# Expert stage on sorted token-expert pairs instead of all experts for all tokens

## What was changed

The routing is worked out on the chip, ahead of attention: the rank of each of the 4096 (token, expert) pairs within its expert is found by products with a triangular and a ones matrix, each expert's pairs are padded to a multiple of 128, and each pair's row number is scattered into a list in DRAM (32 indirect transfers of 128 words). There are J = 39 tiles of 128 slots, each of one expert. After the "e" updates, ScalarE writes all normalised rows to DRAM. For each tile GpSimd gathers 128 rows (128 KB), VectorE copies that expert's weights (two pieces of 768 columns) into fixed buffers, reading at an address from a register, the four products are done on 128 columns each, and GpSimd scatters the 128 result rows to the DRAM tensor y_d, one row per pair. When all have landed, two rows per token are read back (4 MB in all), weighed by the pair's weight and added to X. The host's arrays stay the same. Helpers unchanged: mm2 is a plain matmul; link, steps and after order VectorE's own instructions.

```diff
+K2 = 2
+PC = K2 * NT
+J = (K2 * T + E * (P - 1)) // P
+WE = 768
+XR, YR, WR, LAG = 8, 4, 3, 7
...
+    list_d = nc.dram_tensor("list_d", (P * J, 1), U32)
+    xn_d = nc.dram_tensor("xn_d", (T, C), F32)
+    y_d = nc.dram_tensor("y_d", (K2 * T + P * J, C), F32)
...
+        R1 = sb("R1", [P, E, WE], F32, moe)
+        xn = sb("xn", [P, NT, C], F32, moe)
+        W1 = [sb(f"W1{i}", [P, WE], F32, moe) for i in range(WR)]
+        W2 = [sb(f"W2{i}", [P, WE], F32, moe) for i in range(WR)]
+        XG = [sb(f"XG{i}", [P, C], F32, moe) for i in range(XR)]
+        XT = [sb(f"XT{i}", [P, CC, P], F32, moe) for i in range(2)]
+        UT = [sb(f"UT{i}", [P, P], F32, moe) for i in range(2)]
+        GE = [sb(f"GE{i}", [P, 2, QB], F32, moe) for i in range(2)]
+        Z = [sb(f"Z{i}", [P, P], F32, moe) for i in range(2)]
+        YS = [sb(f"YS{i}", [P, C], F32, moe) for i in range(YR)]
+        Y0 = sb("Y0", [P, NT, C], F32, moe)
+        sb("to_KB0", [P, 3072], F32, moe)
+        R2 = sb("R2", [P, E, WE], F32, moe)
+        YC = [Y0, attn]
...
+                    for c in range(CC):
+                        for s in range(2):
+                            at = c * P + s * RK
+                            sp.dma_start(R1[:, :, at:at + RK], w1a[c]).then_inc(moe_w_in, 16)
                     for e in range(E):
-                        half = slice(RK * (e % 2), RK * (e % 2) + RK)
-                        sp.dma_start(w1b[half, e // 2, :], a["w1b"][e][half, :]).then_inc(moe_w_in, 16)
-                    sp.dma_start(w2a[:, :, :, :], a["w2a"].rearrange("(f p) e r -> p f e r", p=P)).then_inc(moe_w_in, 16)
-                    sp.dma_start(w2b[:, :, :], a["w2b"].rearrange("(a p) c -> p a c", p=P)).then_inc(moe_w_in, 16)
-                    load_routes(0)
+                        for s in range(2):
+                            sp.dma_start(R1[RK * s:RK * s + RK, e, C:C + QB],
+                                         a["w1b"][e][RK * (e % 2):RK * (e % 2) + RK, s * QB:s * QB + QB]).then_inc(moe_w_in, 16)
+                    for f in range(NF):
+                        sp.dma_start(R2[:, :, f * RK:f * RK + RK], w2a[f]).then_inc(moe_w_in, 16)
+                    for s in range(2):
+                        sp.dma_start(R2[RK * s:RK * s + RK, :, QB:QB + C], w2b).then_inc(moe_w_in, 16)
+                if i == NQ - 1:
+                    sp.wait_ge(listed, 16 * PC)
+                    sp.dma_start(slot_row[:, :], list_d.rearrange("(p j) o -> p (j o)", p=P)).then_inc(list_in, 16)
...
+            for b in range(NQ):
+                for k in range(K2):
+                    sp.dma_start(YC[k][:, TOKB[b], :],
+                                 y_d[k * T:k * T + T].rearrange("(p j) c -> p j c", p=P)[:, TOKB[b], :]).then_inc(y_in[b], 16)
+            for b in range(NQ):
+                sp.wait_ge(summed, b * 4 + 4)
+                sp.dma_start(out.rearrange("(j p) c -> p j c", p=P)[:, TOKB[b], :], X[:, TOKB[b], :]).then_inc(y_out, 16)
...
+            pool.wait_ge(spare_out, 16)
+            pool.wait_ge(place_ready, 1)
+            for c in range(PC):
+                pool.indirect_dma_start(out=list_d[:, :], out_offset=bass.IndirectOffsetOnAxis(ap=place_u[:, c:c + 1], axis=0),
+                                        in_=row_of[:, c:c + 1], in_offset=None).then_inc(listed, 16)
...
+            def gather_rows(j):
+                if j >= XR:
+                    pool.wait_ge(x_tr, j - XR + 1)
+                pool.indirect_dma_start(out=XG[j % XR][:, :], out_offset=None, in_=xn_d[:, :],
+                                        in_offset=bass.IndirectOffsetOnAxis(ap=slot_tok[:, j:j + 1], axis=0)).then_inc(gathered[j % XR], 16)
+            def scatter_rows(j):
+                pool.wait_ge(ys_ready, j + 1)
+                pool.indirect_dma_start(out=y_d[:, :], out_offset=bass.IndirectOffsetOnAxis(ap=slot_row[:, j:j + 1], axis=0),
+                                        in_=YS[j % YR][:, :], in_offset=None).then_inc(y_sc[j % YR], 16)
+            pool.wait_ge(list_in, 16)
+            pool.wait_ge(tok_ready, 1)
+            pool.wait_ge(xn_out, 16 * NQ)
+            for j in range(J + LAG):
+                if j < J:
+                    gather_rows(j)
+                if j >= LAG:
+                    scatter_rows(j - LAG)
...
+            def normal_rows(t):
+                act.wait_ge(scaled["f"], t // 4 + 1)
+                act.activation(xn[:, t, :], X[:, t, :], ACT.Identity, scale=rs["f"][:, t:t + 1], bias=nm["f"][:, t:t + 1]).then_inc(xn_ready, 1)
...
+            def keep_xT(j):
+                act.wait_ge(x_tr, j + 1)
+                if j >= 2:
+                    act.wait_ge(s1_mm, j - 1)
+                act.activation(XT[j % 2][:, :, :].rearrange("p c t -> p (c t)"), sc_ps[0][:, 0:C], ACT.Copy).then_inc(xt_ready, 1)
+            def gelu(j):
+                act.wait_ge(s2_mm, j + 1)
+                if j >= 2:
+                    act.wait_ge(s3_mm, j - 1)
+                act.activation(GE[j % 2][:, :, :], mx_ps[j % 2][:, :, :], ACT.Gelu).then_inc(gelu_done, 1)
+            for j in range(-3, J):
+                if j + 3 < J:
+                    keep_xT(j + 3)
+                if 0 <= j + 1 < J:
+                    gelu(j + 1)
...
+            v.wait_ge(updated["b"], NT)
+            v.wait_ge(pairs_in, 32)
+            v.wait_ge(rows_made, 3)
+            v.tensor_copy(idx_f[:, :], idx_in[:, :]).then_inc(idx_ready, 1)
+            v.wait_ge(sides_mm, 1)
+            v.tensor_tensor(out=hot_e, in0=sc_ps[0][:, 0:PC].unsqueeze(1).to_broadcast([P, E, PC]),
+                            in1=count_to[:, 0:E].unsqueeze(2).to_broadcast([P, E, PC]), op=ALU.is_equal).then_inc(hot_e_ready, 1)
+            v.tensor_scalar(pair_w[:, :], sc_ps[0][:, PC:2 * PC], gates[:, 3:4], None, ALU.mult)
+            v.wait_ge(ranks_mm, 1)
+            link(v.tensor_tensor_scan(attn[:, 1, :], ones[:, 0:1].to_broadcast([P, C]), sc_ps[1][:, C:2 * C], 0.0, ALU.mult, ALU.add))
+            link(v.tensor_copy(of_e[:, :], run[:, :, PC - 1]))
...
+            link(v.tensor_tensor(out=pos, in0=pos, in1=hot_e, op=ALU.mult))
+            link(v.tensor_reduce(slot_f, pos.rearrange("p e c -> p c e"), AX, ALU.add))
+            link(v.tensor_copy(slot_i[:, :], slot_f))
+            v.tensor_scalar(slot_lo[:, :], slot_i[:, :], P - 1, None, ALU.bitwise_and)
+            link(v.tensor_scalar(slot_hi[:, :], slot_i[:, :], P.bit_length() - 1, None, ALU.arith_shift_right))
+            v.scalar_tensor_tensor(out=place_u[:, :], in0=slot_lo[:, :], scalar=float(J), in1=slot_hi[:, :], op0=ALU.mult, op1=ALU.add).then_inc(place_ready, 1)
...
+            link(v.tensor_scalar(tile_w[:, :], tile_e, float(E - 1), float(WE), ALU.min, ALU.mult))
...
+            v.wait_ge(list_in, 16)
+            v.tensor_scalar(slot_tok[:, :], slot_row[:, :], T - 1, None, ALU.bitwise_and).then_inc(tok_ready, 1)
+            weights_at = [v.value_load(tile_w[0:1, j:j + 1], min_val=0, max_val=(E - 1) * WE) for j in range(J)]
...
+            R1_flat, R2_flat = R1[:, :, :].rearrange("p e w -> p (e w)"), R2[:, :, :].rearrange("p e w -> p (e w)")
+            def keep_w1(j):
+                if j >= WR:
+                    v.wait_ge(s2_mm, j - WR + 1)
+                v.tensor_copy(W1[j % WR][:, :], R1_flat[:, bass.ds(weights_at[j], WE)]).then_inc(w1_ready, 1)
+            def keep_w2(j):
+                if j >= WR:
+                    v.wait_ge(y_mm, j - WR + 1)
+                v.tensor_copy(W2[j % WR][:, :], R2_flat[:, bass.ds(weights_at[j], WE)]).then_inc(w2_ready, 1)
+            def keep_u(j):
+                v.wait_ge(s1_mm, j + 1)
+                if j >= 2:
+                    v.wait_ge(s2_mm, j - 1)
+                v.tensor_copy(UT[j % 2][:, :], sc_ps[1][:, 0:P]).then_inc(u_ev, 1)
+            def keep_z(j):
+                v.wait_ge(s3_mm, j + 1)
+                if j >= 2:
+                    v.wait_ge(y_mm, j - 1)
+                v.tensor_copy(Z[j % 2][:, :], sc_ps[2][:, 0:P]).then_inc(z_ready, 1)
+            def keep_y(j):
+                v.wait_ge(y_mm, j + 1)
+                if j >= YR:
+                    v.wait_ge(y_sc[j % YR], 16 * (j // YR))
+                v.tensor_copy(YS[j % YR][:, :], pv_ps[:, 0:C]).then_inc(ys_ready, 1)
+            v.wait_ge(moe_w_in, 16 * N_MOE_W)
+            for j in range(-3, J + 1):
+                if 0 <= j + 1 < J:
+                    keep_w2(j + 1)
+                if 0 <= j + 2 < J:
+                    keep_u(j + 2)
+                if j + 3 < J:
+                    keep_w1(j + 3)
+                if 0 <= j - 1 < J:
+                    keep_y(j - 1)
+                if 0 <= j < J:
+                    keep_z(j)
             for b in range(NQ):
-                token_block(b, b == NQ - 1)
+                v.wait_ge(y_in[b], 16 * K2)
+                for t in range(4 * b, 4 * b + 4):
+                    n = steps(v.scalar_tensor_tensor(out=X[:, t, :], in0=YC[0][:, t, :], scalar=pair_w[:, t:t + 1], in1=X[:, t, :],
```

(197 more changed lines are left out.)

15 lines of the change are left out of this document (7 added, 8 removed).

## What the kernel has to compute

```python
def _L1_ffn_ref(x, expert_weights, expert_indices, w1_A, w1_B, w2_A, w2_B):
    FF = 1024
    E, RANK, TOPK = (8, 64, 2)
    ...
    order = jnp.argsort(flat_e, stable=True)
    bin_ids = flat_e[order]
    tok = order // top_k
    xr = x.reshape(T, hs)[tok]
    ...
    for e in range(E):
        mask = (bin_ids == e).astype(xr.dtype)[:, None]
        h = jax.nn.gelu(xr @ w1A[e].T @ w1B[e], approximate=False)
        ye = h @ w2A[e].T @ w2B[e]
        out = out + mask * ye
    y = jnp.zeros((T, hs), xr.dtype).at[tok].add(flat_w[order][:, None] * out)
x = x + jnp.tanh(g_ffn[1]) * _L1_ffn_ref(_layernorm(x, axis=-1), L1_ffn_expert_weights, L1_ffn_expert_indices, ...)
```

## The kernel as it stood

| what | value |
|---|---|
| median of three runs | 1835.25 us |
| the profiled execution's own time | 1827.87 us |
| its span | 1826.1 us |
| busy: TensorE / VectorE / ScalarE / GpSimd | 1736.3 / 1327.1 / 1211.0 / 30.2 us |
| mean granted TensorE clock | 0.952 |
| end of the "e" updates, first matmul of the expert stage after the token turns (chain of waits) | 1511.95 us |
| Gelu on ScalarE, 128x1024 (L671) | 128 times, 1021 ns each |

### Its profile

How to read it: one execution, slowest core, us unless ns; L and a number is a source line. 1 busy time by engine, 2 the same in 40 slices (tenths; PEclk the granted TensorE clock), 3 DMA queues, 4 the chain that set the end, 5 groups by cost and what they waited for, 6 DMA issues and landing times.

```text
span 1826.1 us, 26062 instructions
## 1 busy us (share of the span) xinstructions
PE 1736.3 (95%) x9905; PEld 779.0 (43%) x9905; DVE 1327.1 (73%) x2508; ACT 1211.0 (66%) x2304; POOL 30.2 (2%) x61
## 2 busy tenths in 40 slices
PE   3899799999999999999999999999999988999998
PEld 2669344444444444444444444444443243434343
DVE  6763799999999999999999999999996043112020
ACT  3454006888888888888888888887888864353533
POOL 0300000000000000000000000000000000000000
PEclk9869558999999999999999999999999899999999
DMA  5414203000001100000200000050000000000000
GB/s 174 171 18 157 80 1 74 10 1 10 1 10 32 41 10 1 10 10 1 72 1 10 10 1 10 1 148 10 1 1 1 1 24 24 12 24 12 0 12 12
DMA packets 34968, 54.74 MB, mean 30 GB/s; under 512 B 6098, under 2 KB 16916, under 8 KB 34836
## 3 DMA queue, kind: packets, MB, share of 16 engines
q1 hardware_dynamic: 32300, 49.84, 9.3%
q0 software_dynamic: 768, 2.10, 0.4%
q10 hardware_dynamic: 1776, 1.14, 0.2%
HBM read 37.17 MB, written 15.63 MB: 29 GB/s over the span
## 4 chain that ended last, share of the span: by engine, by line
PE 78%; DVE 11%; ACT 8%; issue 2%; DMA 1%; ACTq 0%; DVEq 0%
PE pv_ps L1195 22%; PE sc_ps L1182 16%; PE mx_ps L1157 14%; PE mx_ps L1013 13%; DVE mp L900 7%; ACT PX L645 6%; PE sc_ps L1013 5%; PE pv_ps L1013 4%; PE mx_ps L1154 1%; PE mx_ps L1166 1%; DMA bn<-in_consts 1%; PE mx_ps L1204 1%; PE sc_ps L1032 0%; DVE X L967 0%; PE mx_ps L1182 0%
## 5 line engine op out<-in xcount | busy, mean ns | idle before, releaser
L900 DVE TENSOR_REDUCE mp<-mx_ps 128x1 f32<-128x512 f32 x1792 | 1105.8, 682 | 61.5 <-PE mx_ps L1157 55.9
L645 ACT ACTIVATE PX<-sc_ps 128x512 f32<-128x512 f32 x1798 | 931.6, 604 | 220.8 <-PE sc_ps L1182 219.6
L1182 PE MATMUL sc_ps<-QS,KB 50*128 50x512 f32 x1798 | 592.7, 437 | 3.3 <-ACT PX L645 1.6
L1157 PE MATMUL mx_ps<-KB,QS 48*128 48x512 f32 x1792 | 573.1, 477 | 20.7 <-issue 11.2
L1195 PE MATMUL pv_ps<-PX,Vg 128*32 128x512 f32 (+1 forms) x3712 | 500.8, 609 | 6.6 <-ACT PX L645 6.6
L1182 PEld LDWEIGHTS sc_ps<-QS,KB 50*128 50x128 f32 x1798 | 275.2, 185 | 293.8 <-ACT PX L645 278.5
L1157 PEld LDWEIGHTS mx_ps<-KB,QS 48*128 48x128 f32 x1792 | 278.6, 193 | 272.1 <-DVE mp L900 196.6
L671 ACT ACTIVATE GE<-mx_ps 128x1024 f32<-128x1024 f32 x128 | 124.0, 1021 | 92.4 <-PE mx_ps L1013 92.4
L1195 PEld LDWEIGHTS pv_ps<-PX,Vg 128*32 128x32 f32 (+1 forms) x3712 | 75.9, 108 | 144.8 <-issue 101.1
L1013 PE MATMUL mx_ps<-UT,w1b 64*128 64x512 f32 x512 | 127.4, 616 | 1.9 <-ACT GE L671 1.9
L999 DVE TENSOR_TENSOR Z<-pv_ps,CB 128x512 f32<-128x512 f32 x8 | 5.5, 692 | 121.7 <-PE pv_ps L1013 121.7
(11 more groups left out here) (166 smaller groups left out, 933.5 us busy)
## 6 DMA issues: line engine op xcount, KB each, us to landing
KB<-k_parts SPq DMA_DIRECT2D x56, 128.0 KB, 3.0
k_parts<-PB SPq DMA_DIRECT2D x8, 512.0 KB, 4.3
q_parts<-PB SPq DMA_DIRECT2D x8, 512.0 KB, 4.8
QS<-q_parts SPq DMA_DIRECT2D x32, 128.0 KB, 2.4
KB<-k_parts SPq DMA_DIRECT2D x56, 64.0 KB, 3.1
k_parts<-CP SPq DMA_DIRECT2D x2, 1664.0 KB, 8.4
X<-in_x SPq DMA_DIRECT2D x1, 2048.0 KB, 17.2
QS<-q_parts SPq DMA_DIRECT2D x32, 64.0 KB, 2.3
```

The source lines that it names most:

```text
L645: act.activation(PX[(KT * i + kt) % PR][0:r, h, :], score_bank[n][0:r, :], ACT.Exp, scale=D ** -0.5).then_inc(exp_done, 1)
L900: v.reduce_max(mp[:, 4 * t + q, c:c + 1], bank, AX).then_inc(mx_red, 1)
L1157: ins = pe.matmul(bank, QS[qb][row, j, t * P:(t + 1) * P].bitcast(F32R), KB[g % 2][row, j, c * CH:c * CH + CH].bitcast(F32R), start=True, ...
L1182: pe.matmul(score_bank[n][0:r, :], KB[g % 2][row, j, kt * P:kt * P + r].bitcast(F32R), QS[qb][row, j, :].bitcast(F32R), start=True, stop=T ...
```

## Timing with the edit

The kernel now needs 7.3% less time.

The changed kernel takes 1694.61 us (median of four runs, 1687.75 to 1701.57) beside 1833.55 us before (median of four): ratio 0.9266, 95% interval 0.9231 to 0.9302. The profiled execution took 1693.1 us, its span is 1691.0 us, 135.1 us less than before.

What follows compares the result with a forecast made beforehand. The prediction took VectorE to bound the new rounds. Stage start 1512 us, 13 us ahead, 155 us of rounds and 34 us behind sum to a 1714 us span; it forecast 1718 us, range 1668 to 1788.

Steps and rivals of the forecast that it cites:

- TensorE's columns bound the old stage, and the change takes most of them away: Old expert stage, 314 us: TensorE is the limit, 98.94 of 100 us busy; the change computes about 30% of the columns.
- A round has 21 matmuls at 0.127 us, so TensorE needs 2.7 us: Each tile of the new expert stage: 21 matmuls, priced from 79 in 10 us of trace, take TensorE 2.7 us.
- VectorE becomes the limit, near 2.9 us of work, with waits 3.6 us per round: New rounds: VectorE's two weight copies of about 0.94 us and three smaller copies make 2.9 us, more than TensorE's 2.7.
- 3.6 us per round: Length of one round in the new expert stage: VectorE's 2.9 us of work plus waits and register addresses.
- 43 rounds make 155 us: Main part of the new expert stage: 43 rounds at 3.6 us each, 155 us in all.
- 13 us of head, 34 us of tail: Around the rounds: ahead, rows out, store, first gather (5, 4, 4 us); behind, scatters 4, read-back 20 to 30, sums and store 6.
- The routing chain falls into the wait for the stores; a few us reach the path: Ahead of attention: VectorE's routing work hides in the wait for q and k stores; at most a few us reach the path.
- The rival: Expert rounds: TensorE falls to clock 0.50, indirect transfers slow each other and VectorE; round 8 us, 1900 us; slower by over 1%: 0.04.

## Review

### Why the prediction was right in its size and wrong in its mechanism

Why the time fell: TensorE had next to no gap in the expert stage before (busy 305.2 of 314.2 us) and has none inside the full rounds now (one round per tile of 128 pairs), and the sorted pairs let it move about 30% of the columns (39 tiles of 128 instead of 8 experts times 2048 tokens). Its busy time in the stage fell by 163.0 us to 142.2; the up and down products alone fell from some 243 to 82.3 us. Against that stand 27.9 us more of idle time, most of it in the 11.5 us ahead of the rounds and the 26.9 us behind them; the stage is 135.1 us shorter. Attention took 4.0 us less as well, for a reason that is not known; together that is near the 138.9 us between the two medians. Halving the moved columns of up and down in the old kernel alone took 99.6 us off its span, and issuing these products twice in the new one put 68.9 us onto the stage, all of it on the path: the time follows TensorE's work.

Point by point:

- *TensorE's columns bound the old stage, and the change takes most of them away.* Right: TensorE was busy for 305.2 of 314.2 us there, and is for 142.2 us now.
- *A round has 21 matmuls at 0.127 us, so TensorE needs 2.7 us.* Wrong in two ways. The 79 in a 10 us stretch of the trace were records, and a float32 matmul leaves two, a transpose one; the 21 of a round are 40 records, which at 0.127 us would be 5.1 us. But the 16 matmuls on half the array (64 rows or 64 weight columns) cost 0.064 to 0.068 us a record. Measured: 3.56 us per round, all of it TensorE.
- *VectorE becomes the limit, near 2.9 us of work, with waits 3.6 us per round.* This is the step that failed. VectorE is busy 10.89 of 20 us in the rounds, 1.9 us per round, and TensorE all 20. Two weight copies were put at 0.94 us each from other operations in the trace (a copy out of PSUM, an operation with two inputs); they took 0.55 and 0.67 us. With these copies cut to 64 columns the round stayed at 3.56 us and the time at 1693.87 us. The Trainium skill, VectorE: DVE Perf Modes, section The perf-mode tier table, has a float32 copy within SBUF run in a mode of double rate, and the section Why PSUM operands drop a tier has one that reads PSUM run at the single rate; the trace agrees. Within SBUF 64 columns took 0.185 us and 768 took 0.55, which is 0.52 ns for each further column; out of PSUM 128 columns took 0.29 us and 256 took 0.425, 1.05 ns each.
- *3.6 us per round.* That it came out (3.56) is luck. It was 2.9 us of VectorE's work, which is 1.9, plus 0.7 us for waits and register addresses, for which it had no row; the 3.56 us are TensorE's work, which it put at 2.7. It is no evidence for the mechanism: a change that spared VectorE would have been forecast to gain and gains nothing.
- *43 rounds make 155 us.* Measured 140.7 us: the first four and the last four rounds hold only part of the products, and 39 times 3.56 us are 138.8.
- *13 us of head, 34 us of tail.* Measured 11.5 and 26.9 us. In the chain of waits the tail is 2.4 us for the last scatter to land, 7.0 us until the second block of the read-back is there, 9.6 us of VectorE's sums, under which the other blocks arrive, and the store and smaller steps. Head, tail and rounds were 1.5, 7 and 14 us too large and make the 23 us by which the span was forecast too long (1714 against 1691.0).
- *The routing chain falls into the wait for the stores; a few us reach the path.* Right. From the memset that follows the last store of q and k to VectorE's first attention maxima it is 2.8 us before and 4.1 us after (194.3 to 197.1, 198.6 to 202.6): 1.3 us.
- *The rival: TensorE waits on VectorE in each tile and its clock falls.* In the full rounds TensorE waits for nobody and the granted clock is 1.00. The lower level (1.2 GHz, 0.50) does appear, in the 12.7 us pause ahead of the first tile, and holds over the first 6 us of the rounds: the first up product took 2.01 us, the next 1.09. The price is some 2.5 us. In the run whose up and down products moved half the columns the level held 10 us longer and cost some 4.6 us more, with TensorE busy without a gap. GpSimd's transfers and VectorE's copies do hold each other up, by 0.25 us at a time, but both engines have room for it: a round takes 3.56 us, not 8.

### What to carry to other kernels

Before naming the engine that a new inner loop will be bound by, price each engine from rows of the same kind: count matmuls in the records that the trace counts, keep half-array products apart from full ones, and price a copy by a copy between the same memories. When a dense computation is cut to the rows that are needed, the gain is the full engine's work that goes, less a head and a tail in which it idles: here 163 us against 28 us. Tiles that a worst-case bound adds cost a whole round each: leaving four of the 39 out took 14.6 us off the stage, more than all of the head.

### What the runs showed of the hardware

- Price of a half-array float32 record (64 rows or 64 weight columns) by moved columns at the full clock, in the chains of waits: 0.234 to 0.240 us at 512 (8 records in 1.87 or 1.92 us), 0.064 to 0.068 us at 128, and at 64 it is 0.065 us with 128 weight columns and 0.038 us with 64. Issued as a second set behind the first, 128 columns cost 0.055 to 0.056 us.
- A VectorE copy within SBUF and the issue of an indirect transfer on GpSimd can hold each other up by 0.25 us. Two cases of the changed kernel, start and us:

```profile
1581.82 0.98 POOL L549 DMA_INDIRECT y_d<-YS,slot_row  x1 [1.30 <-DVE YS L1118]
1582.36 0.80 DVE L1097 COPY W<-R 128x768 f32 x1
```

```profile
1588.94 1.21 POOL L549 DMA_INDIRECT y_d<-YS,slot_row  x1 [1.30 <-DVE YS L1118]
1589.48 0.55 DVE L1097 COPY W<-R 128x768 f32 x1
```

  35 such copies started 0.5 us into a scatter's issue. In 19 of them the copy took 0.8 us instead of 0.55; in the other 16 the issue took 1.21 us instead of 0.97: one of the two pays. The delay does not go by the copy's length, as the same copies cut to 64 columns show: 29 of 35 that started 0.5 us into an issue took some 430 ns, the other six 185, as they do alone.

  It depends on when the copy starts. With up and down issued twice, 32 copies started 0.1 us into a gather's issue, ended before it did, and neither took longer than alone:

```profile
1580.29 0.97 POOL L543 DMA_INDIRECT XG<-xn_d,slot_tok  x1 [0.30 <-issue]
1580.42 0.55 DVE L1097 COPY W<-R 128x768 f32 x1
```

  Since VectorE has room, it costs nothing here. The Trainium skill, SBUF — State Buffer, section Who interferes with whom, has GpSimd and a VectorE copy that uses both ports share one pair of ports, which one of them holds for its whole instruction while the other stands still. The trace agrees that one waits for the other, and differs on the whole instruction: a copy of 0.55 us fits inside an issue of 0.97 us without delay to either, so the issue does not hold the ports throughout.
- An indirect transfer of 128 rows took GpSimd 0.96 to 1.2 us, and about 0.3 us passed before the next; rows of 4 bytes (the 32 list transfers, 0.96 us) took as long as rows of 1 KB.
